# A spiking FFN's scan kept by step, last down sums in their own banks, and R, K, V moved ahead, in an eight-core kernel

### Which function is being tuned?

```python
for e in range(E):
    h = silu(xt @ W1[e]) * (xt @ W3[e])
    out = out + combine[:, e:e+1] * (h @ W2[e])
```

```python
def lif_step(v, x_t):
    v = v + (x_t - v) * 0.5
    s = spike(v - 1.0)        # 1 if v >= 1
    v = v * (1.0 - s)
    return (v, s)
# R, K, V = z Wr, z Wk, z Wv;  r, k, v = their spikes
# h = 0.9 h + k v;  y = r h;  x1 = layernorm(z + y Wo)
# s1 = lif_scan(x1 W1 + b1);  ffn_out = lif_scan(s1 W2 + b2)
# out = layernorm(x1 + ffn_out)
```

### Which lines change?

It does five things.

1. The FFN's guess no longer goes to `f_u` in token order but to `f_guess`, another part of the same buffer, by step: row r holds the 32 pieces of both halves side by side. Each of the last 16 steps writes and reads contiguous elements, 64 in four runs of 16. `ffn_spikes` reads it in token order, 32 elements apart, and writes `f_spike` contiguous. ACT's write of `f_steps` goes row by row: it writes runs of 16 and reads PSUM 16 elements apart.
2. The last down sums of A1 and B2 (`last_down`) go to two other banks, side0 and side2, a tile each, and need not wait for `down_bank`. The products of the first chunk come before those of the second. DVE waits for each tile by itself. A1's stand before B1's first up sums.
3. R, K and V of A: DVE does A1's last weigh and `z_stats(A)` before B1's first gate product, and `z_norm(A)` at (0, 1); PE does `rkv_products(A)` straight behind the transposes, before `down(B1, 0)`.
4. POOL waits for y only inside the branch that redoes the scan.
5. Of A's FFN steps, 4 instead of 6 stand before `x1_stats(B)`.

The diff, cut to its core:

```diff
+        f_guess = experts_f[:, FCH:2 * FCH].rearrange("p c (r s) -> p c r s", r=LONG)
...
+        last_banks = [side0, side2]
...
+        def downs_before(u, e):
+            return u.no * E + e - (u.no > A1.no)
...
+            def last_down(u):
+                n = u.no * E + E - 1
+                for c in range(CHUNKS):
+                    pe.wait_ge(s.gated, CHUNKS * n + c + 1)
+                    for at, j in enumerate(tiles_of(u.half)):
+                        last = mm(last_banks[at][:, 0:C], hidden[:, (E - 1) % 2, c, j * P:(j + 1) * P],
+                                  down_w[:, E - 1, c], start=(c == 0), stop=(c == CHUNKS - 1))
+                        if c == CHUNKS - 1:
+                            last.then_inc(s.last_down_ready, 1)
...
-                        if before and (e, c) == (0, 0):
-                            down(before, E - 1)
...
-            mixture(B1, A1, {(1, 2): lambda: z_features(A), 1: lambda: rkv_products(A)})
+            pe.wait_ge(of_half[B].lo_done, 1)
+            last_down(A1)
+            mixture(B1, A1, {(1, 2): lambda: (z_features(A), rkv_products(A))})
...
-            down(B2, E - 1)
+            last_down(B2)
...
-                    activation(f_steps[:, k, :, first:last].rearrange("p r s -> p s r"),
-                               wide_banks[k][:, 0:HN].rearrange("p (s r) -> p s r", r=LONG), ACT.Identity,
+                    activation(f_steps[:, k, :, first:last],
+                               wide_banks[k][:, 0:HN].rearrange("p (s r) -> p r s", r=LONG), ACT.Identity,
...
-                pool.wait_ge(of_half[h].y_done, 1)
                 with pool.If(count > 0):
+                    pool.wait_ge(of_half[h].y_done, 1)
...
+                own = e == E - 1 and u not in ASIDE
+                if not own:
+                    dve.wait_ge(s.down_ready, downs_before(u, e) + 1)
...
                 for at, j in enumerate(tiles_of(u.half)):
+                    if own:
+                        dve.wait_ge(s.last_down_ready, u.moe * HT + at + 1)
+                    bank = last_banks[at] if own else down_bank[:, at * C:(at + 1) * C]
...
+                    if layer is ffn:
+                        return f_guess[:, c:d, i - warm, h * count:(h + 1) * count]
...
-                v.tensor_scalar(f_spike[:, :, span(h)], f_u[:, :, span(h)], V_TH, None, ALU.is_ge).then_inc(of_half[h].spiked, 1)
+                count = HN // LONG
+                v.tensor_scalar(f_spike[:, :, span(h)].rearrange("p c (s r) -> p c s r", r=LONG),
+                                f_guess[:, :, :, h * count:(h + 1) * count].rearrange("p c r s -> p c s r"),
+                                V_TH, None, ALU.is_ge).then_inc(of_half[h].spiked, 1)
...
+            mixture(A1, {0: lambda: norm_in(B1), (2, 1): lambda: split_in(B1)})
+            weigh(A1, E - 1)
+            z_stats(A)
             rkv_a = rkv_segments(A, SHORT)
-            mixture(B1, A1, {(0, 0): lambda: z_stats(A), (1, 0): lambda: z_norm(A),
-                             **{e: lambda: go_on(rkv_a, 7) for e in range(1, E)}})
+            mixture(B1, {(0, 1): lambda: z_norm(A),
+                         **{e: lambda: go_on(rkv_a, 7) for e in range(1, E)}})
...
-            go_on(ffn_a, 6)
+            go_on(ffn_a, 4)
             x1_stats(B)
```

More of the change, by code:

```diff
@@ L208, in build_program @@
             experts_hi_done pool_lo_done dve_lo_done
-            up_ready silu_done gated down_ready scaled weighed sum_copied
+            up_ready silu_done gated down_ready last_down_ready scaled weighed sum_copied
             wrong_ps wrong_read dve_steps act_steps pool_steps out_stored""".split()
@@ L719, in weigh @@
                 n = u.no * E + e
-                act.wait_ge(s.down_ready, n + 1)
+                act.wait_ge(s.down_ready, downs_before(u, e) + 1)
                 if e == 0:
@@ L1155, in weigh @@
                 n = u.no * E + e
-                dve.wait_ge(s.down_ready, n + 1)
+                own = e == E - 1 and u not in ASIDE
+                if not own:
+                    dve.wait_ge(s.down_ready, downs_before(u, e) + 1)
                 dve.wait_ge(of_half[u.half].comb_done, u.moe + 1)
@@ L1162, in weigh, with mixture @@
                 for at, j in enumerate(tiles_of(u.half)):
+                    if own:
+                        dve.wait_ge(s.last_down_ready, u.moe * HT + at + 1)
+                    bank = last_banks[at] if own else down_bank[:, at * C:(at + 1) * C]
                     source = acc if e else res[u.moe]
                     target = acc if e < E - 1 else moe_out[u.moe]
-                    ins = v.scalar_tensor_tensor(target[:, j], down_bank[:, at * C:(at + 1) * C], comb[:, j, e:e + 1],
+                    ins = v.scalar_tensor_tensor(target[:, j], bank[:, 0:C], comb[:, j, e:e + 1],
                                                  source[:, j], ALU.mult, ALU.add)
                 ins.then_inc(s.weighed, 1)
-            def mixture(u, before, beside):
+            def mixture(u, beside):
                 for e in range(E):
@@ L1175, in mixture @@
                             meanwhile(3)
-                        if before and (e, c) == (0, 0):
-                            weigh(before, E - 1)
                         beside.get((e, c), nothing)()
@@ L1196, in segments, with u_of @@
                 done = [None] * len(columns)
+                def u_of(i, c, d):
+                    if i < warm:
+                        return warm_u[h][:, c:d, 0:count]
+                    if layer is ffn:
+                        return f_guess[:, c:d, i - warm, h * count:(h + 1) * count]
+                    t = h * HN + i - warm
+                    return layer.u[:, c:d, t:t + reach:seg]
                 for i in range(warm + seg):
-                    first, t = h * HN + i, h * HN + i - warm
+                    first = h * HN + i
                     for n, (c, d, fills) in enumerate(columns):
@@ L1205, in segments @@
                             x_i = layer.x[:, c:d, first:first + reach:seg]
-                        u_i = layer.u[:, c:d, t:t + reach:seg] if i >= warm else warm_u[h][:, c:d, 0:count]
+                        u_i = u_of(i, c, d)
                         if i:
@@ L1373, in _ @@
             lo_experts(GROUPS - 1)
-            mixture(A1, None, {0: lambda: norm_in(B1), (2, 1): lambda: split_in(B1)})
+            mixture(A1, {0: lambda: norm_in(B1), (2, 1): lambda: split_in(B1)})
+            weigh(A1, E - 1)
+            z_stats(A)
             rkv_a = rkv_segments(A, SHORT)
-            mixture(B1, A1, {(0, 0): lambda: z_stats(A), (1, 0): lambda: z_norm(A),
-                             **{e: lambda: go_on(rkv_a, 7) for e in range(1, E)}})
+            mixture(B1, {(0, 1): lambda: z_norm(A),
+                         **{e: lambda: go_on(rkv_a, 7) for e in range(1, E)}})
             weigh(B1, E - 1)
@@ L1420, in ffn_b_end @@
                 ffn_spikes(B)
-            mixture(A2, None, {(3, 1): ffn_b_end, 4: lambda: (ffn_check(B), out_check(B)), 5: lambda: g_stats(B),
+            mixture(A2, {(3, 1): ffn_b_end, 4: lambda: (ffn_check(B), out_check(B)), 5: lambda: g_stats(B),
                                6: lambda: x3_stats(B)})
@@ L1425, in _ @@
             split_in(B2)
-            mixture(B2, None, {})
+            mixture(B2, {})
             weigh(B2, E - 1)
```

### What does the profiler show before the change?

How to read it: one execution, slowest core, us unless ns; L and a number is a source line. 1 busy time by engine, 2 the same in 40 slices (tenths; PEclk the granted TensorE clock), 3 DMA queues, 4 the chain that set the end, 5 groups by cost and what they waited for, 6 DMA issues and landing times.

```text
span 191.7 us, 3253 instructions; the slowest of 8 cores (189.3 to 191.7 us)
## 1 busy us (share of the span) xinstructions
PE 157.6 (82%) x1037; PEld 122.1 (64%) x1037; DVE 153.0 (80%) x632; ACT 65.7 (34%) x182; POOL 28.5 (15%) x58
## 2 busy tenths in 40 slices
PE   7999979999999998784038883399589999999992
PEld 2656759999899984342013442143479978899992
DVE  1596887665869999998999988999998996547662
ACT  4169225332454540307000037100235543443330
POOL 4255740610100002030000110001100001100000
PEclk9999999999999999999657999579999999999999
DMA  6599100000000000000000000000000000010000
GB/s 90 186 353 311 65 0 2 0 5 0 0 3 2 0 0 3 0 3 0 0 0 2 0 3 0 0 0 0 0 2 5 0 0 5 0 31 0 2 0 27
DMA packets 2818, 5.27 MB, mean 28 GB/s; under 512 B 368, under 2 KB 1648, under 8 KB 2672
## 3 DMA queue, kind: packets, MB, share of 16 engines
q1 hardware_dynamic: 2800, 5.06, 8.6%
HBM read 4.80 MB, written 0.26 MB: 26 GB/s over the span
## 4 chain that ended last, share of the span: by engine, by line
DVE 47%; PE 40%; issue 5%; ACT 3%; POOL 3%; POOLq 0%; DVEq 0%; ACTq 0%
DVE seg_v L1219 11%; PE down_bank L428 11%; DVE warm_u L1209 7%; PE down_bank L319 4%; DVE hidden L1150 3%; PE up_b L307 3%; PE up_a L307 2%; PE up_b L309 2%; PE up_b L308 2%; DVE rkv_u L1209 2%; DVE experts_f L1209 2%; PE up_a L309 2%; PE up_a L308 2%; DVE experts_lo L1039 2%; DVE rkv_u L1245 2%
## 5 line engine op out<-in xcount | busy, mean ns | idle before, releaser
L319 PE MATMUL down_bank<-warmer 128*128 128x512 bf16 x128 | 35.8, 426 | 11.6 <-DVE rkv_u L1209 10.3
L428 PE MATMUL down_bank<-down_w,hidden 128*128 128x128 f32 x256 | 34.5, 278 | 1.7 <-DVE acc L1165 1.1
L428 PEld LDWEIGHTS down_bank<-down_w,hidden 128*128 128x128 f32 x256 | 31.3, 191 | 3.0 <-issue 2.6
L319 PEld LDWEIGHTS down_bank<-warmer 128*128 128x128 bf16 x128 | 13.2, 107 | 27.7 <-DVE rkv_u L1209 10.7
L1219 DVE SCALAR_TENSOR_TENSOR seg_v<-warm_u 128x64 f32<-128x64 f32 (+2 forms) x106 | 20.9, 213 | 0.9
L698 ACT ACTIVATE silu<-up_a 128x256 f32<-128x256 f32 x32 | 12.3, 385 | 22.8 <-PE up_a L309 18.8
L307 PE MATMUL up_a<-x_hi,experts_lo 128*128 128x256 f32 x56 | 18.7, 335 | 1.0 <-DVE hidden L1150 1.0
L307 PE MATMUL up_b<-x_hi,experts_lo 128*128 128x256 f32 x64 | 18.6, 291 | 0.5 <-DVE hidden L1150 0.4
L309 PE MATMUL up_b<-x_lo,experts_hi 128*128 128x256 f32 x64 | 18.0, 281 | 0.0
L308 PE MATMUL up_b<-x_hi,experts_hi 128*128 128x256 f32 x64 | 18.0, 281 | 0.0
L1150 DVE TENSOR_TENSOR hidden<-silu,up_a 128x256 f32<-128x256 f32 x32 | 13.3, 417 | 4.8 <-ACT silu L698 4.7
(11 more groups left out here) (232 smaller groups left out, 297.9 us busy)
## 6 DMA issues: line engine op xcount, KB each, us to landing
experts_f<-in_experts SPq DMA_DIRECT2D x4, 512.0 KB, 10.2
down_w<-in_down SPq DMA_DIRECT2D x1, 1024.0 KB, 12.8
x_tok<-in_x SPq DMA_DIRECT2D x1, 256.0 KB, 3.3
attn_w<-in_attn_w SPq DMA_DIRECT2D x1, 256.0 KB, 5.7
rkvo_w<-in_rkvo SPq DMA_DIRECT2D x1, 256.0 KB, 11.1
lif_w<-in_lif_w SPq DMA_DIRECT2D x1, 256.0 KB, 11.2
lif_f<-in_lif_w SPq DMA_DIRECT2D x1, 256.0 KB, 12.6
out_x<-moe_out SPq DMA_DIRECT2D x2, 128.0 KB, 1.8
```

The lines of the kernel that those rows point to most:

```text
L319: mm(bank[:], warmer[:, 0:P], warmer[:], start=True, stop=True)
L428: last = mm(down_bank[:, at * C:(at + 1) * C], hidden[:, e % 2, c, j * P:(j + 1) * P], down_w[:, e, c], start=(c == 0), stop=(c == CHUNKS ...
```

### How fast was the old version?

| what | value |
|---|---|
| median of 3 runs | 193.18 us (192.95 to 193.63) |
| the profiled execution | 193.51 us |
| its span on the slowest core, first to last instruction | 191.7 us |
| spans of the cores | 189.3 to 191.7 us |
| mean granted TensorE clock | 0.94 to 0.955 of full speed |
| busy in the span | PE 157.6, DVE 153.0, ACT 65.7, POOL 28.5 us |

### What was predicted before the run?

Chain of waits: DVE 47%, PE 40%, weighed by stage. Gains 0.4 (B1) + 0.4 (A's fill) + 1.0 (107 to 118) - 0.45 (A's spikes) + 0.5 (A2) + 1.25 (end) = 3.1 us, giving 190.1 us; range 189.3 to 192.0.

### What happened to the run time?

The edit saved 1.5% of the run time.

The changed kernel takes 190.34 us (median of 4 runs, 190.23 to 205.62; in the last one half of the chip ran in a slower state, and the comparison leaves it out), the kernel before 193.25 us beside it on the same chip. The ratio is 0.9847 [0.9824, 0.9869], so 2.96 us are gone (193.25 by 0.0153; 2.5 to 3.4 by the interval). The profiled execution took 190.37 us with a span of 188.6 us, against 193.51 and 191.7 before: 3.14 us less.

A forecast was written before the change was run, and what follows sets the result against it.

The forecast's parts named there:

- stage 3: Stretch from 73 to 118 us, said to be paced by DVE alone, with one gap for A's fill.
- Guess kept by step: FFN guess on DVE: 0.05 us off each instruction, 272 to 219 ns; pitch from 0.30 to 0.25 to 0.26.
- Spikes: ffn_spikes on DVE, reading 32 elements apart: 0.45 us lost in A, no cost in B, which has cover.
- rival 2: Spikes take one element at a time, 2.25 us each at the upper end: total 191.95 us; chance 0.24.
- Rival 4: Slower: the spikes' read 32 apart costs much more; total passes 193.8 from a 3.2 us instruction on; chance 0.04.
- ACT's fill: ACT's f_steps writes: PSUM read 16 apart taken as free, 0.2 us each; gain 0.4 us in A.
- rival 1: ACT's PSUM read as dear as the strided write: 0.4 less in each half's fill, total 190.9 us; chance 0.23.
- x1_stats(B) after 4 steps: From 107 to 118 us: k_tok(B) 0.7 earlier, A's spikes at 117.0 instead of 118.0, gain 1.0 us.
- Proof without y's wait: POOL's check: nothing gained in A; PE gains 0.3 us in B, needed for the earlier x1_stats(B) and counted there.
- R, K, V first: In B1: DVE's first R, K copy 1.0 us earlier, gain 0.4, the rest a wait at weigh(B1, 7).
- Rival 3: B1 isn't held by PE: gain 1.0 instead of 0.4 us there, total 189.5 us; chance 0.05.
- A2: 10 or so guess steps ahead of gates and route, cheaper by 0.05 each: 0.5 us gained before 145.17 us.

The follow-up runs named there:

- experiment 1: Changed kernel with the guess written in token order again and the spikes read contiguous: 191.31 us, ratio 0.991 to the kernel before.
- Experiments 11: Changed kernel with 27 instead of 20 idle PE products ahead of A2 and the spikes in two instructions: 190.43 us, ratio 0.985 to the kernel before.
- 12: Changed kernel with 27 idle PE products, spikes in two instructions, two more of A's R, K, V instructions at B1's end, xn one scan later: 190.4 us, 0.985.
- experiment 2: Changed kernel with ACT's old order of f_steps (writes 34 elements apart, PSUM read contiguous): 191.19 us, ratio 0.989 to the kernel before.
- experiment 6: Changed kernel with six instead of four steps of A's guess ahead of x1_stats(B): 190.54 us, ratio 0.987 to the kernel before.
- experiments 5: Changed kernel with POOL waiting for y ahead of its branch again: 190.49 us, ratio 0.985 to the kernel before.
- Experiments 8: Changed kernel with the experts_lo product left out of B1's up sums from expert 2 on, 24 products: 189.61 us, ratio 0.982 to the kernel before.
- 9: Kernel before the change with the experts_lo product left out of B1's up sums from expert 2 on, 24 products: 193.38 us, ratio 1.001.
- experiment 3: Changed kernel with B2's last down sums in down_bank again, behind the weigh of expert 6: 191.31 us, ratio 0.990 to the kernel before.
- experiment 4: Changed kernel with A's R, K, V and A1's last down sums in the old order: 190.65 us, ratio 0.986 to the kernel before.
- experiment 7: Changed kernel with six steps ahead of x1_stats(B) and POOL's wait for y ahead of its branch: 190.41 us, ratio 0.985 to the kernel before.
- Experiment 10: Changed kernel with 27 instead of 20 idle PE products ahead of A2's transposes: 190.5 us, ratio 0.985 to the kernel before.

### Why the prediction came out as it did

**The total.** 190.1 was forecast, 190.34 measured; the gain was put at 3.1 us and is 3.08 in the stages of one core and 3.14 between the profiled executions. The terms of the table bear it out one by one, and no two large misses cancel; but the reason given for the 1.0 of stage 3 did not hold.

**Guess kept by step: held, the size a little over.** 227 ns came for the 219 expected. Where A's chain runs alone the pitch fell from 0.30 to 0.26 us, as forecast. Where it alternates with B's, one instruction of A followed the last by 0.31 before and by 0.27 after. Some stand beside R, K, V of B or wait for other engines, so that over all 31 instructions of A it comes to 0.03 us each (experiment 1).

**Spikes: the size held, the reason is open.** 1.08 us for A's, 0.39 more, at the nearest row's price of 0.45, so rival 2 with its 2.25 us fell. The Trainium skill, Vector Engine (DVE) Microarchitecture Reference, section 5.2, has 2.50 ns a column where both sources, or the destination alone, step by +24 words every element. This instruction steps its one source by 32 words and took 1,080/1,024 = 1.05 ns an element, so that figure did not decide here. Whether the elements still go two at a time is not shown. Experiments 11 and 12 give A's halves of 512 elements at 0.60 to 0.68 us, where the whole took 1.05 to 1.12, so the second 512 cost some 0.9 ns each, not far below the 1.03 that the prediction reads from the earlier trace rows for one at a time. B's took 1.25 us, over the 1.2 that the forecast had named as the sign for pairs, and still ended ahead of PE's products. Rival 4 would have needed 3.2 us.

**ACT's fill: held, rival 1 fell.** 478 ns with PSUM read 16 elements apart, 488 and 471 for the contiguous `f_in`. The Trainium skill, Advanced Engine Details and Errata, section PSUM Cachelines, wants every two consecutive elements side by side. For this read of ACT's, 256 elements of 4 bytes, the trace shows no cost; the write into SBUF with steps of 34 elements is what cost 0.23 us (experiment 2).

**x1_stats(B) after 4 steps: the sum held, the reason behind it did not.** The forecast put the 1.0 down to `k_tok(B)` coming 0.7 earlier, by fewer steps ahead of it, cheaper steps and the freed proof. It did come 0.75 earlier, counted from y of B. But with six steps ahead of it (experiment 6) A's spikes come just as early. The 1.05 is the price of the steps. The proof and the fill are conditions of it, since each would put a wait in their place, 0.20 and 0.41 us before A's spikes (experiments 5 and 2). The two steps of B that were said to fall out of A2 are worth 0.15 at the end, for which the sum had no term of its own.

**Proof without y's wait: mis-sized.** PE gained 0.32 in B (forecast 0.3), and nothing in A, as said. But it was counted as needed whole for `k_tok(B)`, and only 0.19 of it arrives there, 0.17 at the end. What takes the rest was not tried; `k_tok(B)` also waits for POOL there, 0.22 us in the changed kernel.

**R, K, V first: held.** The copy came 0.90 earlier from `x_lo` (forecast 1.0), the weigh 0.30 (0.4), behind a wait of 0.41 (0.6). Where the 0.30 arose was half wrong: the forecast gave PE 0.2 at `up(B1, 2)`, and it had none there. Counted from `x_lo`, PE's last down sums of B1 began 0.17 earlier on core 4, and DVE's start behind their end fell from 0.20 us to 0.04. Experiments 8 and 9 show that PE holds B1 only since the change. That PE and DVE were both busy did not tell which of them held B1. Rival 3 fell: it asked for 1.0.

**A2: held.** 0.57 for 0.5. Experiment 1 gives 0.65 for the steps alone. PE's first full down product came 2.30 us before, past the 1.7 that the forecast asked for; without the 0.16 us by which this core began earlier and the 0.2 it had lost before the change it is 1.94.

**The end: held.** 1.17 for 1.25, and 1.10 when undone.

The parts undone one by one (experiments 1 to 6) cost 1.25 + 0.80 + 1.10 + 0.23 + 0.17 + 0.15 = 3.7 us, more than the 3.08 together. The surplus stands in stage 3: there the guess by token alone costs 1.0 of the 1.05, and the fill and the proof are paid only once it is gone.

### What carries over to other kernels?

When work on a full engine gets cheaper, look for what it had been hiding: here B's fill by ACT would have come onto the path for 0.41 us and a wait on POOL for 0.20, and only mending all three gave the whole gain. An engine's lead of 1 us was worth 0.3, because the other engine in that stage was as full; taking a little work off one engine, before the change and after it, shows whether that one holds the stage. Compare by stages from a common point on a like core: there 0.2 us can be read, while whole-kernel ratios here don't resolve 0.4. Don't read a gain from the shares of the chain: DVE's fell here by more than 10 us where 3 were won.

### What did the runs show of the hardware?

**One core in eight near half clock.** In A2's first 3 us core 7 of the changed kernel ran PE at a granted clock of 0.50, 1.2 GHz, where core 4 had 1.00, 2.4 GHz. The windows of core 4 and then of core 7 (length, busy us (count) of PE, PEld, DVE, ACT, POOL, then clock):

```profile
135.00:138.00 3.00, 2.52 (x18) 1.94 (x17) 2.69 (x13) 1.05 (x3) 0.00 (x0) 1.00 0.00 0
```

```profile
135.00:138.00 3.00, 3.00 (x15) 3.00 (x16) 2.67 (x12) 0.77 (x2) 0.00 (x0) 0.50 0.00 0
```

Its spikes of B came 12.42 us after `x_lo` of A2 instead of 11.94. Before both, PE had stood idle for DVE's `resn`, 1.65 us on core 4 and 1.82 on core 7. But core 2 idled 1.82 too and kept 1.00, as did six cores of the kernel before with 1.82 or 1.83. So the idle time alone does not decide it, and I can't say what does. The kernels of experiments 1 to 7 had it in one to three cores (7 in three), each of them after 1.80 to 1.83 us of standing idle.

What it costs depends on who holds the stage. Core 7 lost 0.48 us. In experiment 9, which has A2 as it was before the change, core 2 ran at 0.53 over the same 3 us, and its spikes of B came 13.36 us after `x_lo` of A2, where core 1 at 1.00 had 13.35. The likely reason, not tried by itself, is that DVE held that part then, and that PE's clock counts once DVE's steps are cheaper.

**Filling the idle time can cost elsewhere.** Experiment 10 gave all eight cores 1.00 at A2's start. But on cores 6 and 7 the clock was low just ahead of it: 0.57 in 126 to 130 us on core 6, where core 0 had 0.50 from 118 to 126 and 0.93 from 126 to 130. There the 27 products themselves ran long. The timeline of core 0 and then of core 6:

```profile
127.68 5.99 PE L325 MATMUL down_bank<-warmer 128*128 128x512 bf16 x27
133.50 0.38 PE L319 MATMUL side<-consts,resn 128*128 128x128 f32 x2
```

```profile
128.21 6.68 PE L325 MATMUL down_bank<-warmer 128*128 128x512 bf16 x27
134.73 0.38 PE L319 MATMUL side<-consts,resn 128*128 128x128 f32 x2
```

Counted from `x_lo`, the products of core 6 began 0.3 us later and took 0.7 longer; the transposes stood behind them, and the end came 1.0 us later than on core 0. A fixed count of idle products is long or short by the clock that they meet. Experiments 11 and 12 have the same 27: all their 16 cores had 1.00 at A2's start, and none lost more than 0.25 us ahead of it, so experiment 10's two late cores are a risk of the count and not its rule.
